# The down product of a gated feed-forward layer as three products of rounded halves

**Trace summary.** One profiled execution on the slowest core, in us unless ns is written; L12 is line 12 of the kernel. 1 busy time (PEld: TensorE's weight loads), 2 busy tenths in 40 slices (PEclk: granted clock), 3 DMA queues, 4 the chain that ended last, 5 costly groups with the idle time before them and its releaser, 6 DMA issues.

```text
span 396.0 us, 6714 instructions
## 1 busy us (share of the span) xinstructions
PE 372.8 (94%) x2234; PEld 255.1 (64%) x2234; DVE 303.9 (77%) x900; ACT 229.6 (58%) x451; POOL 125.7 (32%) x173
## 2 busy tenths in 40 slices
PE   6998999999999999999999999999889899999995
PEld 6666568565665665675664664764435488888884
DVE  2766999997897897897898898795024367999955
ACT  3965443675675685684784774775766836443100
POOL 8377657403303303302302312284395200000000
PEclk9998999999999999999999999999989999999999
DMA  6062540450540540540550558000000000000003
GB/s 201 22 105 47 81 81 4 67 95 10 88 70 4 87 75 6 89 73 4 82 82 3 80 86 319 4 2 0 5 0 2 0 2 0 0 2 0 2 0 106
DMA packets 12907, 19.70 MB, mean 50 GB/s; under 512 B 5492, under 2 KB 8564, under 8 KB 12872
## 3 DMA queue, kind: packets, MB, share of 16 engines
q1 hardware_dynamic: 10328, 18.18, 22.9%
q0 software_dynamic: 1536, 1.07, 1.6%
q10 hardware_dynamic: 1008, 0.02, 0.1%
HBM read 5.26 MB, written 1.05 MB: 16 GB/s over the span
## 4 chain that ended last, share of the span: by engine, by line
PE 69%; DVE 19%; ACT 6%; issue 2%; DMA 2%; SPq 1%; POOL 0%; DVEq 0%; ACTq 0%
PE ps L937 17%; PE ps L963 14%; PE ps L902 13%; DVE ps L1270 11%; PE ps L863 7%; PE ps L765 5%; PE ps L767 5%; PE ps L766 5%; DVE mpart L1263 2%; PE ps L924 2%; ACT pr L713 2%; DMA x_sb<-_attn_hidden_states_dram 2%; DVE mpart L1270 2%; PE ps L847 1%; PE ps L827 1%
## 5 line engine op out<-in xcount | busy, mean ns | idle before, releaser
L713 ACT ACTIVATE pr<-ps 128x512 f32<-128x512 f32 (+2 forms) x320 | 154.8, 571 | 75.8 <-PE ps L963 74.7
L1270 DVE CUSTOM_DVE_ANT_0 ps<-ps,causal 128x512 f32<-128x512 f32 (+3 forms) x256 | 144.9, 615 | 19.0 <-PE ps L902 18.2
L902 PE MATMUL ps<-k_st,q_st 65*128 65x512 f32 (+5 forms) x384 | 120.9, 369 | 3.5 <-DVE mpart L1270 2.8
L963 PE MATMUL ps<-q_st,k_st 67*128 67x512 f32 (+7 forms) x384 | 122.2, 363 | 0.3 <-ACT pr L713 0.3
L963 PEld LDWEIGHTS ps<-q_st,k_st 67*128 67x128 f32 (+1 forms) x384 | 68.3, 191 | 39.4 <-issue 21.5
L902 PEld LDWEIGHTS ps<-k_st,q_st 115*128 115x128 f32 (+1 forms) x384 | 67.9, 190 | 25.8 <-DVE mpart L1270 15.7
L937 PE MATMUL ps<-pr,vx 128*32 128x512 f32 (+3 forms) x768 | 74.1, 497 | 1.9 <-ACT o_sb L699 1.0
L558 POOL TENSOR_SCALAR_AFFINE_SELECT pr<-pr 128x512 f32<-128x512 f32 x64 | 40.5, 634 | 87.7 <-ACT pr L713 87.3
L1263 DVE TENSOR_REDUCE mpart<-ps 128x1 f32<-128x384 f32 (+2 forms) x96 | 54.9, 596 | 7.3 <-PE ps L902 7.0
L937 PEld LDWEIGHTS ps<-pr,vx 128*32 128x32 f32 x768 | 19.4, 109 | 32.1 <-issue 17.4
L1270 DVE DVE_READ_ACCUMULATOR2_ANT mpart<- 128x1 f32 x256 | 36.0, 141 | 0.0
(11 more groups left out here) (190 smaller groups left out, 497.5 us busy)
## 6 DMA issues: line engine op xcount, KB each, us to landing
q_st<-base_hiq SPq DMA_DIRECT2D x28, 64.0 KB
k_st<-base_hik SPq DMA_DIRECT2D x28, 64.0 KB
q_st<-feat_hiq SPq DMA_DIRECT2D x28, 64.0 KB
k_st<-feat_hik SPq DMA_DIRECT2D x28, 64.0 KB
x_sb<-_attn_hidden_states_dram SPq DMA_DIRECT2D x4, 256.0 KB, 6.5
raw<-in_L_ffn_w_gate_dram SPq DMA_DIRECT2D x1, 1024.0 KB, 4.8
raw<-in_L_ffn_w_up_dram SPq DMA_DIRECT2D x1, 1024.0 KB, 7.0
wd<-in_L_ffn_w_down_dram SPq DMA_DIRECT2D x1, 1024.0 KB, 9.1
```

Source lines behind the costliest of these rows:

```text
L713: act.activation(pr[:, s % NP, 2 * hh + vs[0]:2 * hh + vs[-1] + 1, d:BANK], src, ACT.Exp, scale=SCALE).then_inc(exp_done, 1)
L902: mm = pe.matmul(ps[:, slot, at:at + n], q_st[b][0:rows, hh, i * P:(i + 1) * P], k_st[b][0:rows, hh, first:first + n], start=(v == v0), st ...
L963: mm = pe.matmul(ps[:, bank, j * width:(j + 1) * width], k_st[b][0:rows, hh, kt * P:(kt + 1) * P], q_st[b][0:rows, hh, q:q + width], start ...
L1270: ins = dve.tensor_tensor_reduce(out=ps[:, slot, at:at + n], in0=ps[:, slot, at:at + n], in1=causal[:, BANK - n:BANK], scale=1.0, scalar=- ...
```

**Starting point.**

| What | Value |
|---|---|
| Time, median of three runs | 396.06 us (394.73 to 396.07) |
| Profiled execution, its span | 396.0 us |
| TensorE busy (matmul) | 372.8 us, 94% |
| VectorE busy | 303.9 us, 77% |
| ScalarE busy | 229.6 us, 58% |
| GpSimd busy | 125.7 us, 32% |
| Chain that ended last, by engine | PE 69%, DVE 19%, ACT 6% |
| of it the down product (line 863) | 7% |

**Reference program.**

```python
def _L0_ffn_ref(x, w_gate, w_up, w_down):
    def _sparsify_2to4(h):                   # of each four values, the two largest in magnitude stay
        B, S, I = h.shape
        g = h.reshape(B, S, I // 4, 4)
        a = jnp.abs(g)
        _, idx = jax.lax.top_k(a, 2)
        pos = jnp.arange(4)
        mask = (pos == idx[..., 0:1]) | (pos == idx[..., 1:2])
        return (g * mask.astype(g.dtype)).reshape(B, S, I)
    h = jax.nn.silu(jnp.einsum('bsh,hi->bsi', x, w_gate)) * jnp.einsum('bsh,hi->bsi', x, w_up)
    h_sparse = _sparsify_2to4(h)
    return jnp.einsum('bsi,ih->bsh', h_sparse, w_down)
...
x = _layernorm(x + attention(x, ...), axis=-1)
x = _layernorm(x + _L0_ffn_ref(x, w_gate, w_up, w_down), axis=-1)
```

**Modification.** The down product in three fp32r products.

Each of the 64 fp32 products of the down product becomes three fp32r products: high by high, high by low, low by high. The down weights are split by VectorE in three parts (a rounded copy and a subtraction each) in the first steps of the last head pair. ScalarE copies each masked chunk, rounded, in its stream of Silus and magnitudes: behind the Silu of chunk m comes the rounding of chunk m - 7, and the last seven stand behind the last magnitude. GpSimd subtracts to get the low halves of chunks 0 to 11, VectorE those of the last unit (12 to 15), directly behind its masking. TensorE's first four down products wait for eight low halves of GpSimd, the last four for all twelve and for VectorE's four. Some tiles lie at other places in SBUF.

```diff
...
         p, g, kt = steps[s]
         if g == 1 and kt == (3 if p < PAIRS - 1 else 2):
             here.append(("turn_out", p, 0))
+        if p == PAIRS - 1 and g == 0 and kt > 0:
+            here.append(("halves", kt - 1))
         if p == PAIRS - 1 and g == 1:
 
             here += {3: [("at", 0), ("at", 1)], 4: [("wo", 0), ("wo", 1)], 7: [("yt", 0), ("yt", 1)]}.get(kt, [])
...
         wg_lo = sb("wg_lo", [P, KC, SETS, 4, P], F32R, side="right")
         wu_hi = sb("wu_hi", [P, KC, SETS, 4, P], F32R, side="right")
         wu_lo = sb("wu_lo", [P, KC, SETS, 4, P], F32R, side="right")
-        wd = sb("wd", [P, HC, D], F32, side="right")
+        wd_hi = sb("wd_hi", [P, HC, D], F32R, side="right")
         unsplit = ExitStack()
+        wd = sb("wd", [P, HC, D], F32, unsplit, side="right")
         raw = [sb(f"raw{n}", [P, 2 * I], F32, unsplit, side="right") for n in range(2)]
         unsplit.close()
+        hid_lo = [sb(f"hid_lo{n}", [P, 4, BANK], F32R, side="right") for n in range(3)]
         early = ExitStack()
         sq = [sb("sq0", [P, 2, S], F32, early)]
         gauss = [sb("gauss0", [P, 2, S], F32, early)]
...
         yt_hi = sb("yt_hi", [P, KC, S], F32R)
         yt_lo = sb("yt_lo", [P, KC, S], F32R)
         sg = sb("sg", [P, 4, BANK], F32)
-        hid = [sb("hid0", [P, 4, BANK], F32)]
-        at_hi = sb("at_hi", [P, KC, BANK], F32R)
-        at_lo = sb("at_lo", [P, KC, BANK], F32R)
+        hidden0 = ExitStack()
+        hid = [sb("hid0", [P, 4, BANK], F32, hidden0)]
+        hidden0.close()
+        hid_lo.append(sb("hid_lo3", [P, 4, BANK], F32R))
+        turned = ExitStack()
+        at_hi = sb("at_hi", [P, KC, BANK], F32R, turned)
+        at_lo = sb("at_lo", [P, KC, BANK], F32R, turned)
+        turned.close()
+        last_hi = sb("hid_hi3", [P, 4, BANK], F32R)
+        wd_lo = sb("wd_lo", [P, HC, D], F32R)
         hid += [sb(f"hid{n}", [P, 4, BANK], F32) for n in range(1, 3)]
+        hid_hi = [sb(f"hid_hi{n}", [P, 4, BANK], F32R) for n in range(3)] + [last_hi]
         hid.append(vx[:, 4:8].rearrange("p t h e -> p t (h e)"))
         mag = vx[:, 0:4].rearrange("p t h e -> p t (h e)")
         beats = sb("beats", [P, 6, BANK], BF16)
         sums = sb("sums", [P, 4, BANK], BF16)
-        wins = sb("wins", [P, 4, BANK], BF16)
-
 
         x_loaded = [sem(f"x_loaded{n}") for n in range(4)]
         w_loaded, spl_loaded = [sem(f"w_loaded{n}") for n in range(4)], sem("spl_loaded")
...
         mag_ready, compared = sem("mag_ready"), sem("compared")
         summed = sem("summed")
         sparse_ready = sem("sparse_ready")
+        wd_high, wd_low, hid_high, hid_low, last_low = (sem(n) for n in ("wd_high", "wd_low", "hid_high", "hid_low", "last_low"))
         out_ready, stored = sem("out_ready"), sem("stored")
 
 
...
                     split(m, n, src, hi, lo)
             assert not work
             blend_sum(PAIRS - 1, 1)
+            for j in range(8 * SETS - 4):
+                h = hid[j // 4][:, j % 4, :]
+                pool.wait_ge(hid_high, j + 1)
+                pool.tensor_tensor(hid_lo[j // 4][:, j % 4, :], h, hid_hi[j // 4][:, j % 4, :].bitcast(F32), ALU.subtract).then_inc(hid_low, 1)
 
 
         def magnitude(act, m):
...
 
                 act.wait_ge(compared, u)
             act.activation(mag[:, c, :], hid[u % 4][:, c, :], ACT.Abs).then_inc(mag_ready, 1)
+
+        def hidden_high(act, j):
+            act.wait_ge(sparse_ready, j + 1)
+            act.activation(hid_hi[j // 4][:, j % 4, :], hid[j // 4][:, j % 4, :], ACT.Copy).then_inc(hid_high, 1)
 
         def deviation(act, n, tiles):
 
...
                         magnitude(act, marked)
                         marked += 1
                     made = m + 1
+                    if m >= 7:
+                        hidden_high(act, m - 7)
             magnitude(act, 8 * SETS - 1)
+            for j in range(8 * SETS - 7, 8 * SETS):
+                hidden_high(act, j)
             for m, tiles in enumerate(LAST_TILES):
                 deviation(act, 3 + m, tiles)
 
...
                 tok = slice(P * (t % TPG), P * (t % TPG + 1))
                 for c in range(4):
                     m = 4 * (u % SETS) + c
-                    mm = pe.matmul(ps[:, bank, 0:D], hid[u % 4][:, c, tok], wd[:, m, :], start=(m == 0), stop=(m == HC - 1))
+                    mm = three(ps[:, bank, 0:D], (hid_hi[u % 4][:, c, tok], hid_lo[u % 4][:, c, tok]),
+                               (wd_hi[:, m, :], wd_lo[:, m, :]), m == 0, m == HC - 1)
                 return mm
 
             seen = []
 
             def item(it):
-                if it[0] in ("rows", "d", "mul", "lo"):
+                if it[0] in ("rows", "halves", "d", "mul", "lo"):
                     return
                 if it[0] == "a":
                     opening_use(it[1])
...
                 mm.then_inc(s_full, 1)
 
             for s in range(len(steps)):
-                mine = list(at_step[s])
+                mine = [it for it in at_step[s] if it[0] != "halves"]
                 for t in range(len(parts[s])):
                     scores(s, t)
 
...
 
             pe.wait_ge(ring_free, ring_at[("yt", 1)] + 1)
             pe.wait_ge(prep, 16)
-            pe.wait_ge(raw_loaded[2], 16)
+            pe.wait_ge(wd_low, 3)
             n = -1
             for use in F_ORDER:
                 kind = use[0]
...
                 else:
                     t = use[1]
                     nn = t // TPG
-                    pe.wait_ge(sparse_ready, 4 * SETS * (nn + 1))
+                    pe.wait_ge(hid_low, (4 * SETS, 8 * SETS - 4)[nn])
+                    if nn == 1:
+                        pe.wait_ge(last_low, 4)
                     for u in range(nn * SETS, (nn + 1) * SETS):
                         mm = down(t, u, bank)
                 mm.then_inc(f_pe, 1)
...
                     continue
                 if it[0] == "lo":
                     feature_low(it[1])
+                    continue
+                if it[0] == "halves":
+                    few_chunks = slice(*((0, 3, 6, HC)[it[1]:it[1] + 2]))
+                    if it[1] == 0:
+                        dve.wait_ge(raw_loaded[2], 16)
+                    dve.tensor_copy(wd_hi[:, few_chunks], wd[:, few_chunks]).then_inc(wd_high, 1)
+                    dve.wait_ge(wd_high, it[1] + 1)
+                    dve.tensor_tensor(wd_lo[:, few_chunks], wd[:, few_chunks], wd_hi[:, few_chunks].bitcast(F32),
+                                      ALU.subtract).then_inc(wd_low, 1)
                     continue
                 slot = ring_bank[min(r, len(ring) - 1)]
                 if it[0] == "rows":
...
                         add_beats(dve, u)
                         add_wins(dve, u)
                         keep(dve, u)
+                        dve.wait_ge(hid_low, 4)
+                        for j in range(4 * u, 4 * u + 4):
+                            h = hid[u % 4][:, j % 4, :]
+                            dve.wait_ge(hid_high, j + 1)
+                            dve.tensor_tensor(hid_lo[u % 4][:, j % 4, :], h, hid_hi[u % 4][:, j % 4, :].bitcast(F32),
+                                              ALU.subtract).then_inc(last_low, 1)
                 else:
                     t = use[1]
                     dve.tensor_tensor(x_sb[:, t, :], ps[:, bank, 0:D], y[:, t, :], ALU.add).then_inc(f_dve, 1)
```

More of the change, by code:

```diff
@@ L177, in build_kernel @@
     vector_items = before + [it for here in at_step for it in here] + after
-    ring = [it for it in vector_items if it[0] not in ("rows", "a", "d", "mul", "lo")]
+    ring = [it for it in vector_items if it[0] not in ("rows", "halves", "a", "d", "mul", "lo")]
     ring_at = {it: r for r, it in enumerate(ring)}
     last_steps = (PAIRS - 1) * SPP
-    few = len(ring) - len([it for here in at_step[last_steps:] + [after] for it in here if it[0] != "rows"])
+    few = len(ring) - len([it for here in at_step[last_steps:] + [after] for it in here if it[0] not in ("rows", "halves")])
     ring_bank = [r % NR if r < few else r % (NR // 2) for r in range(len(ring))]
@@ L208, in build_kernel @@
         attn = sb("attn", [P, T, D], F32)
-        o_sb = sb("o_sb", [P, 2, BANK], F32)
+        outputs = ExitStack()
+        o_sb = sb("o_sb", [P, 2, BANK], F32, outputs)
+        outputs.close()
+        wins = sb("wins", [P, 4, BANK], BF16)
         mpart = sb("mpart", [P, PIECES, T, KC, 2], F32)
@@ L224, in build_kernel @@
         spt = sb("spt", [P, KC, 3, HD], F32)
-        spsq = sb("spsq", [P, KC, 2, HD], F32)
+        spsq = otmp[:].rearrange("p t h v d -> p (t h v d)")[:, HPC * HD:HPC * HD + KC * 2 * HD].rearrange(
+            "p (c j d) -> p c j d", c=KC, j=2)
         half = sb("half", [P, HPC], F32)
```

**Estimate beforehand.** TensorE was taken to set the end: waits leave 1.25 us gained, 394.8 us, and the clock's fall of 1.65 us gives 396.5 us. With a microsecond or two allowed for interference, the likeliest was 396.6 us, range 394.0 to 400.0.

**After the run.** Change in run time: +3.0%.

| | Before | After |
|---|---|---|
| Time, median | 396.06 us (394.73 to 396.20) | 408.33 us (404.55 to 410.36) |
| Ratio, 95% interval | | 1.030 (1.027 to 1.034) |
| Span of the profiled execution | 396.0 us | 407.4 us |
| TensorE's last down product ends | 391.4 us | 402.9 us |

The change made the kernel slower by 12.3 us.

A forecast was written before the change was run, and what follows sets the result against it.

The forecast's parts named there:

- a microsecond or two: Feed-forward layer: allowance for GpSimd's twelve subtractions, 18.5 us in all, interfering with VectorE's masking beside them.
- its worst case: GpSimd delays VectorE's last masking by 3.7 us and TensorE's clock falls in the pause: 394.8 + 3.7 + 1.65 = 400.1 us.
- its sum with no interference at all: TensorE's last four down tiles end at 390.2 us against 391.45 us before: 1.25 us gained, 394.8 us.
- the clock's fall: After a TensorE pause in the down product, about 3.3 us at half speed lose 1.65 us, giving 396.5 us.
- The first four tiles were to start near 365 us: TensorE's down product: first four tiles start about a microsecond late, waiting for chunk 7's rounding and GpSimd's 1.54 us subtraction.
- A 256-column fp32r product: TensorE's down product: each advances by 0.12 us, so a tile's 24 products take 2.88 us.
- The four subtractions at the end: VectorE, behind the last masking at 376.14 us: 0.62 us each, bringing the last low half to 378.7 us.
- The splitting of the weights: On VectorE where it is mostly idle (busy 0.86 us between 280 and 290 us): should cost nothing.
- the 4.6 us that the product was to save: TensorE's whole down product takes 23.0 us instead of 27.64 us, if TensorE never waits.

**Why the prediction was wrong.**

The prediction was 396.6 us, about no change, with 394.0 to 400.0 as its range; the kernel took 408.33 us, 3% more than before.

**The main cause.** GpSimd's twelve subtractions (1.30 us each where nothing holds them up) and VectorE's comparisons, additions and maskings, which all read two inputs in SBUF, exclude each other instruction by instruction. VectorE's stretch from its first wide comparison to its last masking grew from 42.6 to 52.8 us, and the last four down tiles wait for that masking. With GpSimd's subtractions cut to one column, TensorE reading high halves in place of the missing low ones, and all else of the change in place, the stretch was 42.6 us again and the kernel took 396.28 us, against 395.84 us for the kernel before, measured beside it. With only the roundings and GpSimd's subtractions added to the old kernel, its plain fp32 product untouched, it took 407.04 us. The Trainium skill, "SBUF — State Buffer", section "Who interferes with whom", states that a VectorE instruction with two SBUF inputs contends with a GpSimd instruction that reads SBUF, that the lock on the ports they share is exclusive, and that the order of issue decides which of the two blocks. The traces agree: 2.34 us for 1.22 in the comparison behind a subtraction, and 0.68 us, unchanged, for the product that reads PSUM and one SBUF tile beside a subtraction.

**The step that failed.** The prediction saw that GpSimd would run beside VectorE's masking and that this masking now decides when the last low half is there, but it mis-sized the price: it allowed a microsecond or two, and 3.7 us in its worst case, a fifth of GpSimd's time (18.5 us by its count) taken by guess. Its likeliest time, 396.6 us, is 0.1 us above its sum with no interference at all and the clock's fall (394.8 + 1.65 us). Measured, the interference was 10.2 us, two thirds of the 15.6 us that twelve subtractions of 1.30 us take. With this and the 2.6 us that the clock cost, its own sum gives 394.8 + 10.2 + 2.6 = 407.6 us, against 408.33 us measured. The trace of the kernel before showed the blocking, in a place where it cost little:

```profile
293.62 1.17 DVE L1296 TENSOR_TENSOR rw<-rec,blend 128x16 f32<-128x16 f32 x1
```

```profile
293.63 1.13 POOL L547 TENSOR_SCALAR wu_hi<-raw 128x512 fp32r<-128x512 f32 x1
```

This small VectorE instruction with two SBUF inputs took 0.17 to 0.18 us the fifteen other times; here it took 1.17 us and ended 0.03 us behind GpSimd's rounding of a weight. One more of its kind took 0.67 us for 0.17 (at 62.23 us); otherwise VectorE was mostly idle or read PSUM there while GpSimd worked on whole tiles. How often it could happen in the feed-forward layer was there to count, too: eleven of a unit's fifteen VectorE instructions read two inputs in SBUF.

**A step that failed with it.** The first four tiles were to start near 365 us. They started at 369.5 us, since the rounding of chunk 7 stands in ScalarE's stream behind the magnitude of chunk 13, which waits for VectorE, itself late by the blocking, and the subtraction of chunk 7 took 1.80 us. With one-column subtractions they started without a pause. The delay cost nothing by itself, because the last four tiles waited for VectorE anyway.

**The clock.** The prediction took 1.65 us for half the clock after a pause. The fall came after both pauses; in the last four tiles 27 products advanced by 0.213 us instead of 0.118, 2.6 us. With idle products put into both pauses the clock stayed up and the kernel took 405.55 us, 2.8 us less in the median and 2.6 us less in the profiled executions, from the first comparison to TensorE's last product. So the mechanism was right and its size too small by a microsecond.

**What held.** A 256-column fp32r product advances by 0.118 us at full clock (0.12 was taken). The four subtractions at the end took 2.49 us (2.5 was taken). The splitting of the weights ended at 278.1 us, VectorE stood idle for 7.0 us behind it, and TensorE didn't wait for it. The balance without interference, 394.8 us, or 396.5 us with the clock's fall, is borne out in the main by the kernel with one-column subtractions at 396.28 us (ratio to the kernel before 0.999 to 1.005): the change gains nothing even then. That it comes so close is in part luck, as that kernel's pause too cost 2.6 us by the clock: in the profiled executions it took 59.55 us from the first comparison to TensorE's last product, 1.6 us more than the 57.94 us of the kernel before.

**What stays open.** Between the changed kernel and the one with one-column subtractions lie 12.0 us in the medians, and 12.9 us in the spans of the profiled executions (407.4 and 394.5 us). Of these 12.9 us, 10.2 lie in VectorE's stretch and 2.9 ahead of it: the first comparison starts at 333.3 us in one and at 330.4 us in the other. That part isn't explained; a start as late and one as early stand in kernels with the old fp32 product, too (333.5 us in the kernel before, 330.6 us with the roundings and GpSimd's subtractions added to it).

**What to carry to other kernels.**

Work handed to an idle GpSimd isn't free for VectorE: look at the operands of the VectorE instructions that will run beside it, and where they read two SBUF tiles, count GpSimd's time as VectorE's, up to the whole of it (here 10.2 of 15.6 us). Here doing the twelve subtractions on VectorE itself took 400.45 us against 408.33, still 1.1% above the kernel before. GpSimd's work does no harm beside instructions that read PSUM, as the unchanged 0.68 us shows; a kernel that moves all of it there was not run. A product made shorter pays only if what feeds it comes earlier too: here the last masking bound the second half, so the 4.6 us that the product was to save came to nothing even without the blocking (396.28 us against 395.84).

**What the runs showed of the hardware.**

That the blocking takes whole instructions, in either direction, was not expected: a subtraction of a single column took 0.19 us beside an instruction that reads PSUM and 1.31 us behind a comparison, and a comparison begun beside a full subtraction finished 1.08 us after it, nearly its own length of 1.22 us. The recorded starts alone don't tell who goes first: a full subtraction begun at 342.03 us, while four maskings in a row were under way, let them finish in their usual 2.49 us and ended 1.17 us behind them. Behind a pause of 3.6 us TensorE was granted half its clock (0.50 between 376 and 380 us, with one-column subtractions); with the pauses filled by idle products down to 0.4 us it stayed at 1.00.
